# Statistics of four images made ahead of the rest, first images loaded by tiles, ten low parts moved to VectorE

### What is the reference?

```python
y = depthwise_conv7x7(x, dw_w) + dw_b
mu, var = mean and variance of y over its channels       # at every pixel
y = (y - mu) * rsqrt(var + 1e-6) * ln_w + ln_b
y = gelu(y @ w1 + b1)                                    # 96 -> 384
gx = sqrt(sum over pixels of y*y)                        # for each image and channel
y = grn_gamma * (y * gx / (mean(gx) + 1e-6)) + grn_beta + y
x = x + y @ w2 + b2                                      # 384 -> 96
out = depthwise_conv3x3(round_to_fixed(x), round_power_of_2(weight)) + round_to_fixed(bias)
```

### What does the change do?

The statistics are made for images 0 to 3 first (112 of 448 columns) and for the other twelve after that, partly by ScalarE; the last channel's square and sum are made by VectorE. The loads of y and of the statistics for images 0 and 1 go by tiles. VectorE makes the low parts of image 0 and of tiles 0 to 2 of image 1. One of the squares of image 0 goes to ScalarE, and the order between the squares and the tiles of image 1 changes; `down` of image 0 begins one tile earlier. ScalarE's function tables for Sqrt and Gelu are loaded by small extra activations. TensorE makes 18 and 32 products whose result is not used, before and after the first transposes of the statistics. The last transposes of stage a and those of the statistics use other PSUM banks, and the store of the tables of stage c moves into stage a.

```diff
 LEAD = 2
-FIRST_LEAD = 3
+VECTOR_LOW = 3
+WARM = (18, 32)
@@ -306,6 +305,35 @@
+        def of_images(v, n0, n1):
+            return v.rearrange("p (q x) -> p q x", q=RP)[:, :, NRUN * n0:NRUN * n1]
+        def in_order(n0, n1):
+            to = rstd_in.rearrange("p (x h) -> p h x", h=RP)[:, :, NRUN * n0:NRUN * n1]
+            v = of_images(rstd, n0, n1)
+            low, high = slice(0, LSTEP), slice(LSTEP, TW)
+            return ((to[low], v[low]), (to[high, 0:RP - 1], v[high, 1:RP]), (to[high, RP - 1], v[high, 0]))
@@ -346,14 +374,14 @@
         def by_vector(i, m, part):
-            return isinstance(i, int) and (i == 0 and (part == 0 or m == 0) or i == NIMG - 1 and part == 1 and m == 0)
-        V_FIRST, V_LAST = MT + 1, 1
+            return isinstance(i, int) and (i == 0 and (m < 2 if part == 0 else m == 0) or i == NIMG - 1 and part == 1 and m == 0)
+        V_FIRST, V_LAST = 3, 1
         def act_squares(i, m, part):
+            n = 2 * MT * i - V_FIRST + MT * part + m
             if isinstance(i, int) and i == 0:
-                return max(m - 1, 0)
-            n = 2 * MT * i - V_FIRST + MT * part + m
+                return max(n, 0)
             return n - V_LAST if isinstance(i, int) and i == NIMG - 1 and part == 1 and m > 0 else n
@@ -459,24 +490,23 @@
             conv_transfers(stages["a"], x_v, y_v, tables_a)
-            sp.wait_ge(lines_made, 2)
-            store_lines(lines_c, lcb, zrow.bitcast(BF16)[:, 0:TW + LPAD], KC)
             for s in range(2):
                 sp.wait_ge(stages["a"][f"st{s}"], 64 * NBODY)
             sp.wait_ge(lines_out, 6 * 16)
...
+            def load_y(i, p, t):
+                sp.dma_start(yraw[:, p, CH * t:CH * t + CH], y_tile(i, t)).then_inc(t_in[p][t], 16)
+            def load_r(i, p, t):
+                sp.dma_start(rb[:, p, CH * t:CH * t + CH], r_tile(i, t)).then_inc(t_in[p][t], 16)
             def load_next(i, p, t):
...
+                load_y(i, p, t)
+                load_r(i, p, t)
@@ -495,13 +525,19 @@
-            load_y(0, 0)
-            sp.wait_ge(r_in[0], 16)
-            load_y(1, 1)
+            for t in range(NCH):
+                load_y(0, 0, t)
+            sp.wait_ge(stat_out, 16)
+            for t in range(NCH):
+                load_y(1, 1, t)
+                load_r(1, 1, t)
             for t in range(NCH):
                 load_x(0, t)
+            sp.wait_ge(stat_rows, 2)
+            sp.dma_start(*stat_rows_of(1, G)).then_inc(stat_out, 16)
             for t in range(NCH):
                 load_next(2, 0, t)
+            sp.wait_ge(stat_out, 32)
@@ -552,6 +588,8 @@
+                    if last and k == 2 * CB - 1:
+                        return
                     pool.wait_ge(wel, 3 * n + 3)
                     need(pool, m2_done, n)
                     pool.tensor_tensor(m2, m2, dsq[:, k % 2, :], ALU.add).then_inc(m2_done, 1)
@@ -571,15 +609,13 @@
-                    if t == (2 if fixed and i == 0 else NCH - 1) and not (fixed and i == NIMG):
+                    if t == (3 if fixed and i == 0 else NCH - 1) and not (fixed and i == NIMG):
                         pool.wait_ge(ss_ready, i + 1)
                         pool.tensor_tensor(gx[:, :], ss3[:, :], halves[:, :], ALU.pow).then_inc(gx_ready, 1)
-                    if not (fixed and i >= NIMG - 1):
+                    if not (fixed and (i >= NIMG - 1 or i == 0 and t < VECTOR_LOW)):
                         low(i + 1, 1 - p, t)
-            for t in range(NCH):
-                low(0, 0, t)
             steps(pool, step)
@@ -710,20 +748,34 @@
-                back(NBATCH - 1, 1, 1)
+                back(NBATCH - 1, 1, 1, psum[:, 0:2, :] if S is stages["a"] else None)
             conv_stage(stages["a"], KA, 0, ((toep_h, xt_h), (toep_h, xt_l), (toep_l, xt_h)), bias_products)
+            def keep_warm(passes):
+                for _ in range(passes):
+                    nc.tensor.matmul(bank[2][:, 0:HID], w1h[:, 0:128], w1h[:, :], start=True, stop=True)
+            def turn_stats(g0, g1):
+                for g in range(g0, g1):
+                    for r in range(2):
+                        a = LSTEP * (1 - r)
+                        mm = nc.tensor.transpose(p_stat[0:IG * NPAIR, 1 - r, W * g:W * g + W],
+                                                 rstd_in[a:a + W, IG * NPAIR * g:IG * NPAIR * (g + 1)], ident[a:a + W, a:a + W])
+                mm.then_inc(stat_t, 1)
+            pe.wait_ge(b1_made, 1)
+            keep_warm(WARM[0])
+            pe.wait_ge(stat_in, 1)
+            turn_stats(0, 1)
+            keep_warm(WARM[1])
+            pe.wait_ge(stat_in, 2)
+            turn_stats(1, G)
             pe.wait_ge(stages["a"]["out"], 2 * NBATCH)
-            pe.wait_ge(stat_in, 1)
-            for g in range(G):
-                for r in range(2):
-                    a = LSTEP * (1 - r)
-                    mm = nc.tensor.transpose(p_stat[0:IG * NPAIR, 1 - r, W * g:W * g + W],
-                                             rstd_in[a:a + W, IG * NPAIR * g:IG * NPAIR * (g + 1)], ident[a:a + W, a:a + W])
-            mm.then_inc(stat_t, 1)
@@ -747,8 +799,7 @@
-                lead = FIRST_LEAD if fixed and i == 1 else LEAD
-                for t in range(NCH + lead):
+                for t in range(NCH + LEAD):
                     if t < NCH and not tail:
                         up(i, p, t)
                     if t == (1 if fixed and i == 1 else 0) and not head:
@@ -756,8 +807,8 @@
                         pe.wait_ge(gx_ready, i)
                         need(pe, v_ready, NCH * (i - 1) - 1)
                         nc.tensor.matmul(p_grn[1 - p], ones[:, :], gx[:, :], start=True, stop=True).then_inc(gsum_done, 1)
-                    if t >= lead and not head:
-                        down(i - 1, 1 - p, t - lead)
+                    if t >= LEAD and not head:
+                        down(i - 1, 1 - p, t - LEAD)
@@ -835,6 +887,8 @@
+                            if rows_too and last and p == 1 and s == CB - 1:
+                                nc.scalar.activation(gnx[:, :], halves[:, :], ACT.Sqrt)
                             if rows_too or s < CB - 1:
@@ -843,6 +897,8 @@
                 if rows_too:
+                    act.wait_ge(var_ready, 1)
+                    nc.scalar.activation(of_images(root, 0, IG), of_images(var, 0, IG), ACT.Sqrt).then_inc(root_ready, 1)
                     out_copy(NBATCH - 1, 1, 1)
@@ -866,16 +922,20 @@
-            act.wait_ge(var_ready, 1)
-            nc.scalar.activation(root, var, ACT.Sqrt).then_inc(root_ready, 1)
             act.wait_ge(stat_rows, 1)
-            act.dma_start(st_dram.ap().rearrange("(g i) (m t) -> (i m) g t", i=IG, t=PAIR),
-                          res1.rearrange("p (g t) -> p g t", g=G)).then_inc(stat_out, 16)
+            act.dma_start(*stat_rows_of(0, 1)).then_inc(stat_out, 16)
+            act.wait_ge(var_ready, 2)
+            nc.scalar.activation(of_images(root, IG, NIMG), of_images(var, IG, NIMG), ACT.Sqrt).then_inc(root_ready, 1)
+            nc.scalar.activation(gnx[:, :], halves[:, :], ACT.Gelu)
             act.wait_ge(stat_out, 16)
-            first = st_dram.ap().rearrange("(i o) t -> i o t", o=1)
-            act.dma_start(rb[:, 0, 0:CH], first[0][:, 0:CH].to_broadcast([C, CH])).then_inc(r_first, 16)
-            act.dma_start(rb[:, 0, CH:HW], first[0][:, CH:HW].to_broadcast([C, HW - CH])).then_inc(r_in[0], 16)
-            act.dma_start(rb[:, 1, :], first[1].to_broadcast([C, HW])).then_inc(r_in[1], 16)
+            for t in range(NCH):
+                act.dma_start(rb[:, 0, CH * t:CH * t + CH], r_tile(0, t)).then_inc(t_in[0][t], 16)
+            act.wait_ge(rstd_made, 1)
+            for to, v in in_order(IG, NIMG):
+                ins = nc.scalar.activation(to, v, ACT.Identity)
+            ins.then_inc(stat_in, 1)
+            act.wait_ge(stat_t, 2)
+            nc.scalar.activation(*stat_images(1, G), ACT.Identity).then_inc(stat_rows, 1)
@@ -1020,46 +1080,45 @@
+                if isinstance(b, int) and n == C - 1:
+                    return
                 dve.scalar_tensor_tensor(out=mean, in0=dev, scalar=rk[:, bass.ds(n, 1)], in1=mean, op0=ALU.mult, op1=ALU.add).then_inc(wel, 1)
                 need(dve, m2_done, n - 1)
                 dve.scalar_tensor_tensor(out=dsq[:, s % 2, :], in0=dev, scalar=ck[:, bass.ds(n, 1)], in1=dev, op0=ALU.mult, op1=ALU.mult).then_inc(wel, 1)
             conv_stage(A, update, setup, finish_setup)
-            dve.wait_ge(wel, 3 * C)
-            dve.wait_ge(m2_done, C)
-            dve.tensor_scalar(var, m2, 1.0 / C, LN_EPS, ALU.mult, ALU.add).then_inc(var_ready, 1)
...
+            def last_square(n0, n1):
+                part = [of_images(v, n0, n1) for v in (dsq[:, 0, :], dev, m2, var)]
+                link(dve.scalar_tensor_tensor(out=part[0], in0=part[1], scalar=ck[:, C - 1:C], in1=part[1], op0=ALU.mult, op1=ALU.mult))
+                link(dve.tensor_tensor(part[2], part[2], part[0], ALU.add))
```

(85 more changed lines are left out.)

### What did one profiled run look like?

The page is one execution under the profiler, slowest core; times in us unless marked ns, Lnnn a source line. Parts: engine busy times, 40 slices in busy tenths (PEclk is TensorE's granted clock), DMA queues, the critical chain, the costliest instruction groups (busy, mean ns, idle before and its releaser), DMA issues.

```text
span 1006.2 us, 22653 instructions
## 1 busy us (share of the span) xinstructions
PE 939.4 (93%) x6342; PEld 694.5 (69%) x6342; DVE 806.6 (80%) x1429; ACT 756.5 (75%) x1331; POOL 415.7 (41%) x357
## 2 busy tenths in 40 slices
PE   5799999999999179999999999999999985999997
PEld 4688888888888166666666666666666643877775
DVE  5688888888888487988888888888888785888876
ACT  3588888888887277789988888899888841666664
POOL 2577777777776164333332333323333100111110
PEclk9799999999999677999999999999999996999999
DMA  7566676777662592655555555555553235899996
GB/s 202 126 206 206 207 208 205 212 209 215 207 204 96 155 249 60 186 150 171 175 167 166 165 169 159 162 172 165 180 166 111 82 107 161 257 310 311 312 309 213
DMA packets 110260, 188.47 MB, mean 187 GB/s; under 512 B 17357, under 2 KB 104036, under 8 KB 107268
## 3 DMA queue, kind: packets, MB, share of 16 engines
q1 hardware_dynamic: 99988, 173.55, 57.9%
q10 hardware_dynamic: 10240, 14.53, 4.8%
HBM read 129.77 MB, written 58.25 MB: 187 GB/s over the span
## 4 chain that ended last, share of the span: by engine, by line
PE 76%; SPq 8%; DMA 5%; DVE 4%; issue 3%; ACT 2%; POOL 1%; ACTq 0%; DVEq 0%; POOLq 0%
PE psum L664 27%; PE psum L743 23%; PE psum L733 6%; PE psum L734 6%; PE psum L735 6%; SPq L371 4%; PE psum L686 4%; PE psum L636 3%; SPq L366 2%; SPq L383 1%; DMA arena_r<-y_scratch 1%; DMA arena<-lines_a 1%; ACT arena L860 1%; DMA arena<-z_scratch 1%; DMA arena_r<-stats_scratch 1%
## 5 line engine op out<-in xcount | busy, mean ns | idle before, releaser
L664 PE MATMUL psum<-arena_r 112*128 112x464 f32 x1536 | 362.1, 386 | 12.2 <-DVE arena_r L997 5.7
L664 PEld LDWEIGHTS psum<-arena_r 112*128 112x128 f32 x1536 | 285.6, 191 | 59.2 <-issue 10.1
L743 PE MATMUL psum<-arena,w2s 128*96 128x448 f32 x672 | 266.6, 541 | 2.8 <-DVE w2s L1109 2.8
L893 ACT ACTIVATE arena<-psum,b1g 128x448 f32<-128x448 f32 x336 | 202.4, 630 | 59.4 <-PE psum L735 59.4
L568 POOL TENSOR_TENSOR arena_r<-arena,arena_r 96x448 fp32r<-96x448 f32 x112 | 136.7, 1220 | 264.7 <-DVE arena_r L1070 238.5
L743 PEld LDWEIGHTS psum<-arena,w2s 128*96 128x96 f32 x672 | 109.8, 164 | 119.4 <-issue 112.0
L733 PE MATMUL psum<-arena_r,w1h 96*128 96x448 f32 x336 | 153.6, 457 | 14.9 <-POOL arena_r L568 14.9
L803 ACT ACTIVATE arena<-psum,bias_a 64x112 f32<-64x112 f32 (+1 forms) x288 | 107.6, 407 | 60.5 <-PE psum L664 58.9
L557 POOL TENSOR_TENSOR arena<-arena 128x448 f32<-128x448 f32 x96 | 111.2, 1158 | 84.0 <-DVE arena L1025 84.0
L791 ACT ACTIVATE arena_r<-psum 112x448 fp32r<-112x448 f32 x192 | 93.4, 541 | 61.5 <-PE psum L636 61.5
L860 ACT ACTIVATE arena<-arena 128x1792 bf16<-128x1792 f32 (+1 forms) x91 | 136.8, 1503 | 2.7
(11 more groups left out here) (100 smaller groups left out, 1043.1 us busy)
## 6 DMA issues: line engine op xcount, KB each, us to landing
arena<-in_x_dram SPq DMA_DIRECT2D x95, 224.0 KB, 5.0
arena<-lines_a SPq DMA_DIRECT2D x46, 448.0 KB
arena<-z_scratch SPq DMA_DIRECT2D x87, 224.0 KB, 4.7
y_scratch<-arena SPq DMA_DIRECT2D x96, 196.0 KB, 4.9
arena<-in_x_dram SPq DMA_DIRECT2D x112, 168.0 KB, 2.6
z_scratch<-arena SPq DMA_DIRECT2D x112, 168.0 KB, 2.0
arena_r<-y_scratch SPq DMA_DIRECT2D x98, 168.0 KB, 2.6
arena_r<-stats_scratch SPq DMA_DIRECT2D x98, 168.0 KB, 3.1
```

The lines of the kernel that those rows point to most:

```text
L664: mm = nc.tensor.matmul(p_conv[s % 2][:, 0:NCOL], w[:, p, s, TW * k:TW * k + TW], v[:, p, s, slot0 + k:slot0 + k + JP, :].rearrange("p j i ...
L743: mm = nc.tensor.matmul(p_o[k][0:C, 0:CH], w2s[:, p, m, :], hid[p][:, m, CH * t:CH * t + CH], start=(m == 0), stop=(m == MT - 1))
L893: nc.scalar.activation(hid[p][:, m, CH * t:CH * t + CH], p_h[m][:, 0:CH], ACT.Gelu, bias=b1g[:, m:m + 1]).then_inc(gelu_done, 1)
```

### How fast was the old version?

| What | Value |
|---|---|
| time, median of three runs | 1006.76 us (1004.44 to 1007.73) |
| the profiled execution: its own time, its span | 1008.35 us, 1006.2 us |
| busy over the span: PE, DVE, ACT, POOL | 93%, 80%, 75%, 41% |
| PE busy in 332 to 342, 342 to 352 us | 0.18, 1.03 us of 10 each |
| PE busy in 352 to 362, 362 to 372, 372 to 382, 382 to 392 us | 9.27, 9.36, 6.12, 9.33 us of 10 each |
| granted TensorE clock in the same six stretches | 0.57, 0.50, 0.56, 1.00, 0.62, 0.70 |
| PE busy and granted clock in 392 to 412 us | 20.00 us of 20, 1.00 |
| distance of the products of `up`, granted clock 1.00 | 0.20 to 0.21 us |

### What was predicted before the run?

TensorE bounds the steady images, unchanged; in the turn it waits for a serial chain, then VectorE. 13.9 us earlier, 5.5 of it at the start, less 1 for the clock: 1006.8 - 13 = 993.8 us, range 988.5 to 999.5.

### Faster or slower?

| | before | after |
|---|---|---|
| time, median | 1006.95 us (1004.44 to 1007.73, 4 runs) | 995.82 us (994.00 to 997.22, 4 runs) |
| span of the profiled execution | 1006.2 us | 993.4 us |
| last product of the first convolution ends | 329.2 us | 328.7 us |
| first product of the first image, after that end | 22.3 us | 16.3 us |
| the mark, after that end | 65.1 us | 55.4 us |

The account below looks back on a forecast made before the run.

Parts of the forecast that it names:

- The first product 5.5 us earlier: Start of the first image: shorter statistics chain, store at 337 us, half a microsecond lost to transfers, first product near 346 us.
- Then VectorE paces, ten tiles, three squares and the sums, until 368.3 us: First two images: VectorE takes 24 us from 344.4 us, then TensorE runs on; 13.9 us earlier, 5.5 from the start.
- One microsecond off for the clock: Before 346 us the clock may fall, and TensorE idles some 6 us before 368 us: 1 us less gain.
- the term for all that follows the first product: From first product to TensorE's last wait: the rest of 13.9 us beyond the start's 5.5, less 1 us for the clock.
- The warming products fit into idle time, and the clock may fall behind them: Before the first image: 18 and 32 products, about 9 us at full clock, in idle time; clock may fall before 346 us.
- The strongest way to the other side: First image: queued loads make tiles 3 us late, half-clock warming delays transposes; seven tiles cost 21 us, 1014 us; slower 0.03.

Follow-up runs that it names:

- four parts that were undone singly: Against the kernel after, one at a time: statistics in one piece 997.64 us, low parts on GpSimd 997.39, no warming products 997.54, second image in whole loads 997.32.
- the kernel with four other parts undone: Kernel after with statistics in one piece, second image in whole loads, squares as before and low parts on GpSimd: 1003.51 us.

### Why the forecast held, and which of its steps missed

The forecast was 993.8 us and the kernel took 995.8 us, against 1007.0 us before. The main cause of the 11.1 us: before the change the turn from the first convolution to the image stage hung on a serial chain (statistics of all images, then the second image's load, then VectorE's squares, then low parts on GpSimd). The change shortens every link, until ScalarE's Gelu and squares, with TensorE's products level beside them, become the chain. Of this, 9.8 us lie between the last convolution product and the point where five tiles of the second image's first products and two of the first image's last products are done. None of the four parts that were undone singly carries it: each cost at most 1.8 us, in the time or in this stretch. With statistics in one piece and whole loads for the second image that stretch is 4.0 us longer, with the squares as before too 5.5 us, with the low parts on GpSimd too 8.2 us, and the time is then 1003.5 us. The last 1.5 to 2.4 us come from smaller parts of the change, which were not taken apart.

- **The first product 5.5 us earlier.** It came 6.0 us earlier (16.3 instead of 22.3 us after the last convolution product). The main terms were right: the reciprocal went from 2.96 to 0.86 us, the table load left the chain, the store went out at 336.3 us against a forecast of 337. With all statistics in one piece the first product came 5.1 us later. This start varies by 1 to 2 us between kernels that do the same up to there, through the transfers.
- **Then VectorE paces, ten tiles, three squares and the sums, until 368.3 us.** This step missed. VectorE kept its pace (1.62 us a tile, nine tiles done by 357.7 us), but ScalarE needed until 360.9 us for 21 Gelu and then until 365.5 us for three squares, and TensorE waited 4.79 us for the Gelu behind them. With these three squares cut to 16 columns, which leaves most pixels out of the sums, the kernel took 991.4 us, 4.4 us less. The forecast had moved a square to ScalarE without counting ScalarE's own chain. Nor did it set its own 1.85 us for nine products against VectorE's 1.6 us a tile: TensorE was busy for 9.99 us of the 10 from 352 us on. Its sum was short too: ten tiles at 1.63, two squares of 2.0, one of 1.5 and 3 us for the rest make 24.8 us, not 24.
- **One microsecond off for the clock.** Too little. After the 4.79 us wait the granted clock was half, and two tiles of nine products took 3.6 to 3.7 us each instead of 1.85, one tile of six 3.87 instead of 2.26: 5.2 us. The kernel before paid 2.1 us at this place (3.73 us for its nine products, 2.46 us for six), and the forecast, which counts from that kernel's times, has these 2.1 us in it and adds one: 3.1 us for what cost 5.2. With the 5.5 + 8.4 - 1 us of the forecast set against 6.0 + 3.7 us measured, the term for all that follows the first product is the one that was too large: 7.4 us where 3.7 came.
- **The warming products fit into idle time, and the clock may fall behind them.** So it was: they ended 4.3 us before the first product, which ran at half clock for 5.0 us. Without them the kernel took 997.5 us, but the extra came from slower transfers ahead of the first product (2.2 us). Without them in the kernel with four other parts undone nothing changed (1003.5 us both). The Trainium skill, page "TensorE: Matmul & The Clock Gate", section "HAM oscillation — how this bites in real kernels", describes waits, there for transfers, that bring the next products back to half clock, time after time. The trace agrees: after the waits of 2.98 and 0.81 us around the transposes, and after the 4.79 us for ScalarE, products are 0.37 us apart instead of 0.20 to 0.21.
- **The strongest way to the other side: transfers that queue and starve the first image, 1014 us.** (1006.8 + 21 - 13 is 1014.8.) It did not come. The transfer engines were busy throughout (243 to 279 GB/s from 342 to 372 us), but behind the first tile, for which VectorE waited 1.66 us, every tile was there when VectorE reached it.

That the sum came near is partly luck: the start was 0.5 us better than forecast, the rest 3.7 us worse, and 1.4 us of the measured gain lies outside the stretch, within the spread of the runs.

### What carries over to other kernels?

Where several engines run nearly level, count each one's own chain through the stretch, including the one that takes over work; the next limit may be 3 us away. Undoing one part of such a change tells little, as the other parts can cover it: undo them together too, and measure in the trace between two points with the same work, since the time alone spreads by 3 us. Products that only keep a clock up did so where they ended 0.5 us before the first real product (with the statistics in one piece); here they ended 4.3 us before it, and it ran at half clock.

### What was not expected of the hardware?

- Low parts on GpSimd made a VectorE rounding beside them take 1.22 instead of 0.39 us, and cost nothing up to the mark while ScalarE and TensorE paced, but 2.7 us once VectorE and GpSimd did.
- Two waits of TensorE of 1.09 and 1.60 us, 2.0 us of products between them, were followed by products at half clock (0.37 us apart).
- The same store of four images' statistics took 1.6 us in one run and 2.6 us in another, and the first broadcast tile 5.2 and 6.4 us: 2 us of a 16 us start.
